# The end of the projection in a state-space and expert kernel: turn sums spread out, norms and rotation ahead of the coefficients, unread TensorE products added

## The chip, the cores and the metric

The kernel runs on one core of a Trainium2 chip. The metric is the device time of one execution in microseconds (us), taken as the median of several runs. The profile and the trace come from one further execution of the same program.

## The reference

The input x holds 8 sequences of 512 tokens with 128 features. It is normalised once, and two branches are added to it:

```python
xn = _layernorm(x)
x = x + attn(xn) + ffn(xn)

# attn, 4 heads of 64, state 128, chunks
proj = u @ W_in          # split into z, x, Bg, Cg, dd_dt, dd_A, trap, angles
a = minimum(-softplus(dd_A), -A_FLOOR); dt = softplus(dd_dt + dt_bias); adt = a * dt
theta = cumsum(angles[..., None, :] * dt[..., None], axis=1)
K = rope(rmsnorm(Bg) + B_bias, theta); Q = rope(rmsnorm(Cg) + C_bias, theta)
beta = sigmoid(trap)
g1 = beta * dt; g2 = (1 - beta) * exp(adt) * dt_prev
# then, chunk by chunk: scores Q K^T with decays, times x, plus the carried state;
# y = (y + D x) * silu(z);  attn = y @ W_out

# ffn: 8 experts, top 2 of a router, exact gelu, weighted sum
```

The change touches the code between `proj` and the first chunk: `dt`, `adt`, `theta` with its sine and cosine, `beta` and `1 - beta`, the two norms, the routing to experts, and the coefficients that the chunks read.

## The kernel before, in words

Every engine has its own instruction stream, written out by hand, and the streams meet only at semaphores (`wait_ge`). An engine never passes an instruction that waits, so the order of a stream is part of the schedule. `after(n)` is a wait of VectorE for step n of the counter `small`; `rstep` is the same for the routing's counter `route`.

The program has these stages. First comes the projection of 32 tiles of 128 tokens (8 sequences n = 0 to 7, four tiles each). Then comes the stage of the change. Then a recurrence over the 16 chunks of sequences 0 to 3, then the experts (39 blocks of rows), then the recurrence over the other 16 chunks.

In the stage of the change, by engine:

- VectorE (L916 to L1128) first makes `dt` and `adt` by a chain of small steps (L916 to L952, a series for softplus), then `beta` and `omega` as 1 plus an exponential (L955, L956), inverted later (L1006, L1007). Between them stands the routing: the best two experts of each token (`top`, L977 to L981), then their counts and places (L1025 to L1067), ending in `sidx` (L1069), which GpSimd's scattering transfers read. Interleaved are eight calls of `reduce_turns(n)` (L1001), which take the whole turns off the angles of sequence n. Then follow the coefficients (L1079 to L1095, steps up to N_SMALL = 40), and the first chunk's bias (`add_bias`, L1108) and rotation (`rotate`, L1118 to L1124).
- TensorE waits for `adt`, makes its running sums (L1303, L1304) and the transpose of `ell` (L1306), then the running sums of angles `theta(n)` (L1312, L1314) in banks 0 and 1 by turns, each after `reduce_turns(n - 2)` has freed its bank. Among them are the routing sums (L1320, L1321) and the shifted `omega` (L1324, L1325). Then come the output half of the first tile's projection (`zx`), `keep_busy`, which issues products into bank 1 that nothing reads, the first transposes (L1344) and the first scores (L1352).
- ScalarE rounds the turns (`turns(n)`, L627), makes sine and cosine (`sine_cosine(n)`, L632 to L636), then the first chunk's norms (L655, L656 into `bcn`), the exponentials of the decays (L650), `zx_out` (L661, L662) and `kq_out` (L666, L667), and the second chunk's norms. `turns(n + 2)` follows `sine_cosine(n)`.
- GpSimd makes the products of angles and `dt` (L423), then masks (L437) and scattering transfers (L442, twelve after the first mask, four after each of the next).

`kq` holds the angles and turns in this stage and the rotated K and Q afterwards, so the first bias may be written only once all `theta(n)` are done, and the second once all sines are. `em` is shared by the routing and the exponentials.

## Time and profile before

| what | value |
|---|---|
| timed runs | median 485.58 us, 485.46 to 487.63 us (3 runs) |
| profiled execution, its time | 487.39 us |
| profiled execution, its span | 485.6 us |
| busy: TensorE, VectorE, ScalarE, GpSimd | 77%, 84%, 72%, 51% of the span |
| TensorE's mean granted clock | 0.954 of full |

All times of the trace count from the start of the span. Engines are named as in the profile: PE is TensorE's matmuls, PEld its weight loads, DVE is VectorE, ACT is ScalarE, POOL is GpSimd. A row of an engine's order in time gives the start, the time from the first start to the last end, the line and its tiles (`kq<-bcn,rowp` writes kq and reads bcn and rowp), how many instructions it merges (x2) and, in brackets, how long the engine was idle before it and who released it. Neighbouring instructions of one engine overlap a little.

### The profile page before, as it was taken

The page shows a single profiled execution, that of the slowest core. Times are in us where ns is not written, and L with a number is a line of the kernel's source. Part 1 is how long each engine was busy: PE and PEld are TensorE (multiplying, and loading weights), DVE is VectorE, ACT ScalarE, POOL GpSimd, SP SyncE. Part 2 cuts the span into 40 slices and gives each one's busy share as a digit, 9 for nine tenths or more (in the row PEclk, how much of TensorE's full clock was granted, in tenths as well). Part 3 has the DMA queues.
Part 4 walks back from the last instruction along what each step waited for, and adds up shares of the span by engine and source line. Part 5 has one row for each costly group of instructions (what it writes and reads, how often), then busy time and mean ns, then how long its engine had stood idle before and what let it go on. Part 6 is the DMA issues. An engine that isn't in the chain of part 4 may idle for free.

```text
span 485.6 us, 10494 instructions
## 1 busy us (share of the span) xinstructions
PE 376.1 (77%) x2991; PEld 305.0 (63%) x2991; DVE 408.6 (84%) x981; ACT 350.9 (72%) x1055; POOL 248.6 (51%) x303
## 2 busy tenths in 40 slices
PE   1578457777887887785989999999968797687875
PEld 1356335456776776664667777777757586576764
DVE  3878898867998988975799899989998979789995
ACT  2667717856879789767777777777768768578686
POOL 6345235478677666704077768666775652101100
PEclk9999859988999999989789999999999889999999
DMA  8940014112222412028233433343296978321420
GB/s 230 353 162 0 1 53 169 55 51 88 68 72 83 124 61 60 29 70 123 50 77 86 95 88 86 89 95 89 64 302 101 167 103 146 67 67 43 76 56 23
DMA packets 70294, 46.42 MB, mean 96 GB/s; under 512 B 36464, under 2 KB 59776, under 8 KB 70240
## 3 DMA queue, kind: packets, MB, share of 16 engines
q1 hardware_dynamic: 56896, 31.84, 25.4%
q0 software_dynamic: 13056, 13.65, 13.1%
q8 instruction: 27, 0.44, 0.4%
q10 hardware_dynamic: 288, 0.27, 0.3%
q14 instruction: 27, 0.22, 0.2%
HBM read 23.60 MB, written 17.01 MB: 84 GB/s over the span
## 4 chain that ended last, share of the span: by engine, by line
DVE 38%; PE 32%; ACT 14%; issue 10%; SPq 3%; DMA 2%; DVEq 0%; ACTq 0%
DVE hh L1222 6%; PE bank L1352 5%; DVE hh L1220 4%; PE bank L1445 3%; PE bank L1344 3%; ACT xc L687 3%; PE bank L1375 2%; DVE kq L1108 2%; DVE mm L1151 2%; PE bank L1406 2%; ACT y L700 2%; DVE yg L1182 2%; PE bank L1400 2%; PE bank L1426 2%; ACT hf L752 2%
## 5 line engine op out<-in xcount | busy, mean ns | idle before, releaser
L532 POOL DMA_INDIRECT results_by_token<-el,shift x70 | 74.2, 1060 | 43.1 <-DVE el L1232 29.1
L442 POOL DMA_INDIRECT rows_by_expert<-x_all,sidx x64 | 67.0, 1047 | 17.7 <-issue 17.4
L752 ACT ACTIVATE hf<-bank,bu 128x256 f32<-128x256 f32 x156 | 62.0, 476 | 11.1 <-PE bank L1428 7.0
L437 POOL TENSOR_SCALAR_AFFINE_SELECT ee<-el 128x512 f32<-128x512 f32 x32 | 24.6, 770 | 83.3 <-ACT em L650 83.1
L1445 PE MATMUL bank<-proj,hh 128*128 x312 | 58.5, 275 | 7.8 <-DVE hh L1222 5.7
L1222 DVE TENSOR_TENSOR hh<-hf,hh 128x512 f16<-128x512 f32 x78 | 55.3, 710 | 2.7
L1446 PE MATMUL bank<-proj,hh 128*128 x312 | 56.0, 220 | 0.0
L1352 PE MATMUL bank<-kqt 128*128 128x128 f32 x264 | 39.9, 297 | 12.3 <-ACT kqt L666 9.8
L1426 PE MATMUL bank<-rp,x_all 128*128 128x256 f16 x156 | 44.3, 284 | 5.1 <-DMA rp<-rows_by_expert 5.0
L1344 PE MATMUL bank<-ident,kq 128*128 128x128 f32 x264 | 36.3, 282 | 14.7 <-DVE kq L1124 14.7
L1108 DVE TENSOR_TENSOR kq<-bcn,rowp 128x512 f32<-128x512 f32 x66 | 43.3, 696 | 4.5 <-ACT bcn L656 4.5
L1352 PEld LDWEIGHTS bank<-kqt 128*128 128x128 f32 x264 | 34.3, 203 | 19.5 <-ACT kqt L666 16.5
L1427 PE MATMUL bank<-rp,x_all 128*128 128x256 f16 x156 | 44.2, 283 | 0.0
L1428 PE MATMUL bank<-rp,x_all 128*128 128x256 f16 x156 | 44.1, 283 | 0.0
L1220 DVE CAST hh<-hf 128x512 f16<-128x512 f32 x78 | 34.0, 436 | 11.4 <-ACT hf L752 10.5
L1445 PEld LDWEIGHTS bank<-proj,hh 128*128 128x128 f16 x312 | 30.6, 98 | 19.4 <-issue 16.0
L650 ACT ACTIVATE em<-ee,nell 128x128 f32<-128x128 f32 x132 | 42.4, 403 | 0.0
L1344 PEld LDWEIGHTS bank<-ident,kq 128*128 128x128 f32 x264 | 30.0, 147 | 17.8 <-DVE kq L1124 17.8
L1266 PE MATMUL bank<-wh,xh 128*128 128x316 f16 (+1 forms) x97 | 31.9, 329 | 9.5 <-ACT xh L566 3.1
L1392 PEld LDWEIGHTS bank<-xg,mm 128*128 128x128 f32 x256 | 34.4, 196 | 6.3 <-DVE mm L1151 1.5
L687 ACT ACTIVATE xc<-xs_raw,coef 128x64 f32<-128x64 f32 x128 | 34.0, 347 | 0.0
L700 ACT ACTIVATE y<-bank,expell 128x64 f32<-128x64 f32 x96 | 22.2, 314 | 15.6 <-PE bank L1375 15.6
(294 smaller groups left out, 1093.8 us busy)
## 6 DMA issues: line engine op xcount, KB each, us to landing
el<-ell_rows SPq DMA_DIRECT2D x36, 256.0 KB, 4.1
rows_by_expert<-cs SPq DMA_DIRECT2D x1, 5280.0 KB, 19.2
x_all<-x SPq DMA_DIRECT2D x16, 256.0 KB, 6.3
x_all<-results_by_token POOLq DMA_DIRECT2D x16, 256.0 KB, 6.2
out<-cs SPq DMA_DIRECT2D x8, 256.0 KB, 2.3
rp<-rows_by_expert SPq DMA_TRANSPOSE x78
results_by_token<-el,shift POOLq DMA_INDIRECT x70
rows_by_expert<-x_all,sidx POOLq DMA_INDIRECT x64
```

The source lines that it names most:

```text
L442: pool.indirect_dma_start(xg32, bass.IndirectOffsetOnAxis(ap=sidx[:, 2 * t + k:2 * t + k + 1], axis=0), rows32[:, t, :], None).then_inc(sc ...
L532: pool.indirect_dma_start(yt_dram, bass.IndirectOffsetOnAxis(ap=yidx[:, 2 * n + t:2 * n + t + 1], axis=0), result_home(n, t), None).then_i ...
L687: a = sc.activation(xc[:, j % 2, c], xs_raw[:, j % 2, c], ACT.Copy, scale=coef[:, bass.ds(i * (TB * NH) + (j * NH + h), 1)])
L752: g = sc.activation(hf[:, half, c * RB:(c + 1) * RB], up_banks[par][half][:, c * RB:(c + 1) * RB], ACT.Gelu, bias=bu[:, 2 * half + c:][:, ...
L1108: s = v.tensor_tensor(k4[:, q], bcn[:, q * P:(q + 1) * P].unsqueeze(1).to_broadcast([P, NH, P]), b4[:, q], ALU.add)
L1220: v.tensor_copy(h, f).then_inc(S["h_hi"], 1)
L1222: v.tensor_tensor(l, f, h, ALU.subtract).then_inc(S["h_lo"], 1)
L1344: m = te.transpose(bank[2 + q][:, h * P:(h + 1) * P], kq[:, par, (q * NH + h) * P:(q * NH + h + 1) * P], ident[:, :])
L1352: m = te.matmul(bank[4][:, h * P:(h + 1) * P], kqt[:, 0, h * P:(h + 1) * P], kqt[:, 1, h * P:(h + 1) * P], start=True, stop=True)
L1426: te.matmul(ps, w_hi, xgt[:, r, 0, :], start=True, stop=False)
L1445: te.matmul(ps, h, w[:, bass.ds(e2, 2 * P)], start=(c == 0), stop=False)
L1446: te.matmul(ps[:, 0:P], l, w[:, bass.ds(e2, P)], start=False, stop=False)
```

## The change

In the order of the streams:

- ScalarE no longer makes `exp(trap)`. VectorE inverts `beta` alone and makes `omega` as 1 minus it.
- `reduce_turns` keeps its eight calls, at other places among VectorE's steps.
- VectorE does the first chunk's bias and rotation right after the routing and ahead of the coefficients. The bias waits for all `theta(n)` (`theta_mm`) and the rotation for the first cosine, and no longer for all cosines.
- ScalarE does the first chunk's norms between `sine_cosine(5)` and `sine_cosine(6)`, after step 30 (the end of the inverse roots), and the second chunk's norms right behind the sines and the first bias. `kq_out(0)` comes before `zx_out(0, 0)`, and only the latter waits for step 40.
- TensorE issues eight more unread products when step 11 of `small` is done (L937), ahead of the sums of `adt`. `zx` waits for seven reductions and not eight.

```diff
-N_Q8, N_SS, N_DT, N_DECE, N_SMALL = 2, 6, 21, 22, 40
+N_Q8, N_SS, N_SERIES, N_DT, N_DECE, N_ROOT, N_SMALL = 2, 6, 11, 21, 22, 30, 40
...
-            sc.activation(omega[:, 0:TH].rearrange("p (t h) -> p t h", h=NH), trap, ACT.Exp).then_inc(S["small_act"], 1)
...
-            for n in range(B):
-                sine_cosine(n)
-                if n + 2 < B:
-                    turns(n + 2)
-
...
-            act.wait_ge(S["small"], N_SMALL)
-            norms(lambda c: slice(c, c + P), r_bc[:, 0, 0:1], r_bc[:, 1, 0:1])
+            for n in range(B):
+                sine_cosine(n)
+                if n + 2 < B:
+                    turns(n + 2)
+                if n == 5:
+                    act.wait_ge(S["small"], N_ROOT)
+                    norms(lambda c: slice(c, c + P), r_bc[:, 0, 0:1], r_bc[:, 1, 0:1])
+            act.wait_ge(S["kq_biased"], 2)
+            norms(lambda c: slice(NP1 + c, NP1 + c + P), r_bc[:, 0, 1:2], r_bc[:, 1, 1:2])
             act.wait_ge(S["e_masked"], 1)
             act.wait_ge(S["route"], R_ALL)
             exps(0, lambda h: slice(h, h + 1))
+            kq_out(0)
+            act.wait_ge(S["small"], N_SMALL)
             zx_out(0, 0)
-            kq_out(0)
-            act.wait_ge(S["kq_biased"], 2)
-            norms(lambda c: slice(NP1 + c, NP1 + c + P), r_bc[:, 0, 1:2], r_bc[:, 1, 1:2])
...
             v.tensor_scalar(beta[:, 0:TH], beta[:, 0:TH], 1.0, None, ALU.add).then_inc(S["om_shift"], 1)
-            v.tensor_scalar(omega[:, 0:TH], omega[:, 0:TH], 1.0, None, ALU.add).then_inc(S["om_shift"], 1)
...
             reduce_turns(0)
 
+            dve.wait_ge(S["om_shift"], 2)
+            v.reciprocal(beta[:, 0:TH], beta[:, 0:TH]).then_inc(S["om_shift"], 1)
             dve.wait_ge(S["om_shift"], 3)
-            v.reciprocal(omega[:, 0:TH], omega[:, 0:TH]).then_inc(S["om_shift"], 1)
-            v.reciprocal(beta[:, 0:TH], beta[:, 0:TH]).then_inc(S["om_shift"], 1)
+            v.tensor_scalar(omega[:, 0:TH], beta[:, 0:TH], -1.0, 1.0, ALU.mult, ALU.add).then_inc(S["om_shift"], 1)
             reduce_turns(1)
...
+            reduce_turns(2)
             rstep(v.memset(reset[:, :], 1.0))
...
             rstep(v.tensor_tensor_scan(upto[:, :], reset[:, :], cnt[:, :], 0.0, ALU.mult, ALU.add))
-            reduce_turns(2)
-            dve.wait_ge(S["small_act"], 4)
+            reduce_turns(3)
+            dve.wait_ge(S["small_act"], 3)
             n = step(v.reciprocal(r_bc[:, :, :], r_t[:, :, :]))
...
             n = step(v.tensor_tensor(r_bc[:, :, :], r_bc[:, :, :], r_t[:, :, :], ALU.mult))
-            after(n)
+            assert n == N_ROOT
+            after(n)
+            reduce_turns(4)
...
+            reduce_turns(5)
             te_ = rp[:, :, :].rearrange("p a n -> p (a n)")[:, 0:XBPAD * NE].rearrange("p (s e) -> p s e", e=NE)
...
-            reduce_turns(3)
             rstep(v.tensor_reduce(ts_, te_, AX_X, ALU.add))
...
             rstep(v.tensor_tensor(cnt[:, :], upto[:, :], cnt[:, :], ALU.subtract))
-            reduce_turns(4)
+            reduce_turns(6)
...
             for k, oh in enumerate((oh1, oh2)):
-                reduce_turns(5 + k)
                 rstep(v.tensor_tensor(tmp, oh, lg2, ALU.mult))
                 rstep(v.tensor_reduce(slot[:, 0:T, k], tmp, AX_X, ALU.add))
+                if k == 0:
+                    reduce_turns(7)
...
-            reduce_turns(7)
-
...
+            dve.wait_ge(S["theta_mm"], B + 2)
+            add_bias(0, 0)
+            dve.wait_ge(S["cos_made"], 2)
+            rotate(slice(0, 2 * P), 0, 0)
+
...
             assert n == N_SMALL
             dve.wait_ge(S["cos_made"], B + 1)
-            add_bias(0, 0)
-            rotate(slice(0, 2 * P), 0, 0)
...
+            def keep_busy(n):
+
+                for _ in range(n):
+                    te.matmul(bank[1][:, :], xh[:, 0:P], wh[:, 0:512], start=True, stop=True)
+
+            pe.wait_ge(S["small"], N_SERIES)
+            keep_busy(8)
             pe.wait_ge(S["om_shift"], 1)
...
-            pe.wait_ge(S["reduced"], B)
+            pe.wait_ge(S["reduced"], B - 1)
             pe.wait_ge(S["proj_out"], T)
             zx(slice(0, P))
+            pe.wait_ge(S["reduced"], B)
             keep_busy(8)
```

The coefficients' lines (L1072 to L1097) are moved as a block behind the new bias and rotation; the other waits for `small_act` and `om_shift` count one or two less, for the instructions that are gone.

## Rows read from the trace of the kernel before

**Rows 1.** The profile's page, part 1: busy time, share of span, instructions.

```profile
PE 376.1 (77%) x2991; PEld 305.0 (63%) x2991; DVE 408.6 (84%) x981; ACT 350.9 (72%) x1055; POOL 248.6 (51%) x303
```

**Rows 2.** Stretches: start:end length, busy (x) PE PEld DVE ACT POOL, PEclk, DMA, GB/s.

```profile
73.00:97.50 24.50, 18.24 (x72) 11.11 (x71) 20.53 (x55) 19.37 (x35) 13.14 (x28) 1.00 0.31 109
```

**Rows 3.** VectorE's waits, 66 to 105: total us, times, longest.

```profile
DVE kq L1001 <- ACT sz L627: 0.7, 2, 0.4
DVE kq L1001 <- ACT xg L627: 0.6, 1, 0.6
```

**Rows 4.** VectorE in order of time: start us, us [idle before].

```profile
64.77 0.22 DVE L948 TENSOR_SCALAR el<-el 128x128 f32<-128x128 f32 x1
...
65.58 0.44 DVE L956 TENSOR_SCALAR omega<-omega 128x128 f32<-128x128 f32 x1
...
72.37 0.56 DVE L994 TENSOR_TENSOR mm<-em 128x256 f32<-128x256 f32 x1
...
73.57 0.94 DVE L1006 RECIPROCAL omega<-omega 128x128 f32<-128x128 f32 x1
74.43 0.89 DVE L1007 RECIPROCAL beta<-beta 128x128 f32<-128x128 f32 x1
...
77.47 0.29 DVE L1020 TENSOR_TENSOR gg<-bank,beta 128x128 f32<-128x128 f32 x1 [0.58 <-PE bank L1325]
...
94.04 0.30 DVE L1079 TENSOR_TENSOR u<-proj,r_bc 128x128 f32<-128x128 f32 x1
...
97.52 1.29 DVE L1108 TENSOR_TENSOR kq<-bcn,rowp 128x512 f32<-128x512 f32 x2 [0.87 <-ACT bcn L656]
...
104.69 1.37 DVE L1108 TENSOR_TENSOR kq<-bcn,rowp 128x512 f32<-128x512 f32 x2 [3.62 <-ACT bcn L656]
```

**Rows 5.** ScalarE in order of time: start us, us.

```profile
90.64 0.58 ACT L627 ACTIVATE xg<-bank 128x512 f32<-128x512 f32 x1
...
92.83 0.58 ACT L627 ACTIVATE sz<-bank 128x512 f32<-128x512 f32 x1
...
96.71 0.39 ACT L655 ACTIVATE bcn<-proj,r_bc 128x128 f32<-128x128 f32 x1
```

**Rows 6.** Chain that ended last, in order of time: start us, us, what.

```profile
60.95 0.43 DVE el L940
...
65.37 0.80 PE bank L1303 x2
...
67.42 1.71 PE bank L1312 x2
69.13 2.56 PE bank L1314 x6
...
73.97 0.43 PE bank L1320 x2
...
75.69 1.30 PE bank L1314 x6
...
98.87 2.55 PE bank L1332 x6
```

**Rows 7.** Table of stretches again, for the granted clock (PEclk, columns as rows 2).

```profile
58.20:71.80 13.60, 6.07 (x14) 3.96 (x15) 12.81 (x30) 3.82 (x11) 3.39 (x9) 0.50 0.06 22
...
99.10:102.50 3.40, 3.40 (x13) 1.96 (x12) 1.94 (x6) 1.40 (x6) 2.54 (x3) 0.50 0.13 45
...
112.80:116.20 3.40, 3.40 (x18) 3.40 (x18) 2.21 (x5) 1.45 (x6) 2.78 (x4) 0.50 0.22 72
...
109.50:112.70 3.20, 1.48 (x11) 1.14 (x11) 3.20 (x8) 1.68 (x6) 2.70 (x4) 1.00 0.24 84
```

**Rows 8.** GpSimd's second mask of the loop; ScalarE's exponentials that read it.

```profile
109.85 0.87 POOL L437 TENSOR_SCALAR_AFFINE_SELECT ee<-el 128x512 f32<-128x512 f32 x1
...
122.05 1.28 ACT L650 ACTIVATE em<-ee,nell 128x128 f32<-128x128 f32 x4
```

**Rows 9.** TensorE in order of time: the second chunk's transposes.

```profile
110.29 1.09 PE L1344 MATMUL bank<-ident,kq 128*128 128x128 f32 x8 [0.85 <-DVE kq L1124]
```

57 lines of the change are left out of this document (27 added, 30 removed).

## The prediction

> **What bounds the kernel now.** I read the views in this order. The page's shares come first [rows 1]: VectorE is the busiest engine, but its 84% is a mean over stages. Next is the table of stretches. In the one that the change is about, from the end of the projection to the first chunk of the recurrence, VectorE is busy 20.5 of 24.5 us, and TensorE, ScalarE and GpSimd all less [rows 2]. VectorE's waits and its own order in time show what breaks it up [rows 3, 4]: 0.58 us for TensorE ahead of L1020, 1.3 us ahead of the reductions of L1001, then 0.87 us ahead of the first chunk's bias and 3.62 us ahead of the second's (both L1108, both for the norms on ScalarE). The reader is to see that from 65 to 105 us VectorE either works or waits for something that was itself late because VectorE had ordered its work badly: once it is fed, ScalarE makes a sine and cosine every 2.19 us (L627 at 90.64 and 92.83 [rows 5]), but its last pieces come late, since L1001 was handed out in bunches. The chain of waits gives TensorE's prices [rows 6], and the granted clock of a few stretches tells which of them are low-clock prices [rows 7]. Behind the stage stands a loop over 16 chunks, then the experts, then 16 more chunks, each started by semaphores of the one before. I found no transfer there that starts by itself at a fixed time: what this stage saves, the rest starts earlier by.
>
> **The change part by part.** All is summed to one point: the start of the second chunk's bias, 104.69 us [rows 4]. From there on both kernels issue the same things in the same order.
>
> (a) *omega by subtraction.* Removed: one exponential on ScalarE (hidden, its engine idles before 66 us), and on VectorE L956 and the reciprocal L1006. A busy time overlaps the next by some 0.08 us (L1006 starts 73.57, L1007 74.43: 0.86 us for a busy 0.94), so they cost 0.36 and 0.86 us. Added: one multiply-add of 128x128. Its bounds are L948 (0.22) and L956 (0.44, with GpSimd at work beside it); I take 0.25, as GpSimd rests at that moment, plus the wait's step, which is inside that figure. Gain 0.36 + 0.86 - 0.25 = 0.97 us, between 0.8 and 1.0.
>
> (b) *Eight unread products at step 11 of the chain.* They have no reader, so they can only help by the clock or hurt by being in the queue. Step 11 has ended when L940 starts, at 60.95. A product took 2.55/6 = 0.425 us at the low clock (L1332 at 98.87), so eight end at about 64.4, and the first real product starts at 65.37 [rows 6]: 1 us of room, cost nothing. The benefit: the clock is at its half level (1.2 GHz) from 58.2 to 71.8 [rows 7]; it rose 6.4 us after the work that began at 65.37, and in another place (low for 99.1 to 102.5) some 3.7 us after the work that began at 98.87. By these two, a start at 60.95 lets it rise between 64.6 and 67.4. Then the sum of angles n = 0 (L1312 and L1314), which starts at 67.4 or a little earlier, takes 2.16 us, as n = 2 did from 73.97 + 2 x 0.43 (two pairs of routing products) to 75.69 + 1.30, and not 1.71 + 2.56 = 4.27 [rows 6], and n = 1 ends at 71.5 instead of 73.97. VectorE meets this only at L1020. With (a) it would be there at 77.47 - 0.58 - 0.97 = 75.9. TensorE: the routing products start when L994 ends (72.93 - 0.36 = 72.6, instead of behind n = 1 at 73.97), 0.86 us; n = 2, 2.16 us; the shift products and the step to L1020 77.47 - 76.99 = 0.48 us: 76.1. So 0.58 us of waiting shrinks to about 0.2: gain 0.35 us. If the clock does not rise early, TensorE serves L1020 at 77.47 as before, and (a)'s 0.97 us is lost in that wait too: then (a) and (b) together give nothing, 1.3 us less.
>
> (c) *Reductions spread out.* No instruction is added or taken; VectorE's work from L1020 to the last reduction stays 15.3 us (94.04 - 77.47, less 1.29 us of waits [rows 3]). What must hold is that each n is ready when VectorE comes to it. With L1020 at 76.1 it comes at 77.4, 79.6, 81.8, 84.3, 87.0 and 89.6 for n = 2 to 7. ScalarE starts its first sine when the first reduction ends (72.6 + 0.6), behind one table load; at one n per 2.19 us it has the rounded turns ready at 76.7, 78.9, 81.1, 83.3, 85.5 and 87.8. The smallest room is about 0.7 us, so all 1.29 us of waits go: gain 1.29 us, between 0.3 (if ScalarE comes a little over that room late at every turn) and 1.3. TensorE needs 2.16 us per n and follows.
>
> (d) *Norms, bias and rotation ahead of the coefficients.* Before, 94.04 to 104.69 is 10.65 us: coefficients 2.6 (to 96.65, where the wait before 97.52 begins), wait 0.87, bias and rotation 3.56, wait 3.62 [rows 4]. After: bias and rotation 3.56, coefficients 2.6, no wait if the norms are there. The first norms run on ScalarE behind sine 5, by 88.5; VectorE asks at 91.5. The second norms wait for the first bias (92.8) and end at 93.5; VectorE asks at 97.6. Gain 0.87 + 3.62 = 4.49 us. What waits behind the norms on ScalarE is sine 6 and 7, later by 0.6 us (ended 92, asked for at 95 or after). Behind the second wait stand four exponentials with one table load (to 96.0) and then the copies of the first transposes, which TensorE delivers at 96.2: no delay. The norms, a Copy, ran straight behind a Sin before [rows 5], so moving them between two sines brings no load. What is late next: the copy of zx waits for step 40 (97.6) and ends at 98.3, and VectorE wants it at 98.9, behind the bias. First scores: TensorE ends them at 98.5, wanted at 99.9. The transfers out of GpSimd follow sidx (L1069), which comes only 1.6 us earlier: GpSimd's next mask (109.85 [rows 8]) comes at about 108.3, while the exponentials that read it, at 122.05, move to 115: the room shrinks from 11 us to 6 and stays positive; GpSimd then wins about 0.9 us per chunk.
>
> (e) *The first output products released one reduction earlier* and 0.36 us from (a) ahead of them: hidden, nothing.
>
> **The sum:** 0.97 + 0.35 + 1.29 + 4.49 = 7.1 us. Against the profiled execution's own time: 487.39 - 7.1 = 480.3 us (its span is 485.6, with 1.8 us around it). That execution is 1.8 us over the median of the three timed runs (485.46, 485.58, 487.63), near their upper end, so for the median I forecast 485.58 - 7.0 = **478.6 us**.
>
> **A place where row and rule meet.** After its products end at 109.4, TensorE does only transposes in the stretch 109.5 to 112.7 (1.48 us of 3.2 busy), and the clock then was half for 112.8 to 116.2 [rows 7]. The changed kernel has a like stretch: products to 94.1, transposes at 95.1 to 96.2. The Trainium skill (TensorE: Matmul & The Clock Gate, Part 4: PE-mode transpose) says that a transpose does not count as busy in the same way; by that rule the clock falls there whatever else is right. Its price, worked out from rows, is rival 2.
>
> **Rivals.**
> 1. *The early products don't raise the clock in time.* For it: the work that began at 65.37 needed 6.4 us. Against: eight unbroken wide products, like those at 98.87. Gain 7.1 - 1.3 = 5.8: 479.8 us.
> 2. *The clock falls inside the first chunk.* At the low level a stretch of 3.4 us does the work of 1.7. Four plus five unread products and the scores lie between the transposes and the products of xw, which would start at about 99.8 as soon as xw is there; nothing queued ahead of them ends later than 99.6 at the full clock, so they would start 1.5 us late. Before the next transposes TensorE idled 0.85 us (L1344 at 110.29 [rows 9]), so 0.65 us come through. Before the change a like stretch is low from 99.1 to 102.5 [rows 7]; what it costs there is in my base. Gain 6.4: 479.2 us.
> 3. *ScalarE becomes the bound.* Two sines, the norms and the load cost it more than I take, and each reduction waits 0.3 us or more, six times: gain 7.1 - 1.8 = 5.3: 480.3 us.
> 4. *Slower: low clock elsewhere.* Everything behind the stage shifts against the chip's clock changes. Rows 7 price one low stretch at 1.7 us at most. The change pays until 7.1/1.7 = 4.2, so with five more such stretches on the path in the two recurrences and the experts it is slower (485.58 - 7.1 + 8.5 = 487.0 us), and with six by more than 0.5% (488.7 us). For it: after 112 us there are such stretches already, and their place hangs on fine timing. Against: five or six at once.
> 5. *The gain is given back behind the stage*, as GpSimd's masks or a transfer decide when the loop goes on: GpSimd starts its transfers only 1.6 us earlier, so if it binds, the gain is 1.6: 484.0 us. Against: 6 us of room.
>
> **How the numbers follow.** Forecast 0.48, rival 1 0.14, rival 2 0.20, rival 3 0.08, rival 4 0.04, rival 5 0.06. Range: downward one low stretch less on the path (1.7 us off the forecast's 478.6: 476.9, and 0.3 for the rest); upward rival 1 with the upper of the runs shown (479.8 + 2.05 = 481.9). It holds the forecast and rivals 1 to 3. A measurement of this kernel tells about 0.5%, 2.4 us, from no change. Faster by more: forecast and rivals 1 to 3, 0.90, and 0.01 of rival 5 in a mild form. Within: the other 0.05 of rival 5 and 0.01 of rival 4. Slower by more: 0.03 of rival 4.
>
> **What would show it.** omega: L956 and L1006 gone, L1020 near 76.1. Clock: full before 67.5. Reductions: VectorE without a wait between L1020 and sidx, sidx near 91.4. Order: first bias at 91.5, coefficients at 95.0, second bias at 97.6, and its distance to the end of the span as before (381 us). It would be wrong if VectorE waits for the norms or turns over 0.5 us, if the second bias comes at 97.6 and the end does not follow, or if the clock has more low stretches after 105 us than before.

## The result, and the profile after

The kernel before takes 487.09 us (median of 20 runs, 482.17 to 492.3) and the changed kernel 482.30 us (20 runs, 477.54 to 485.77). The ratio is 0.990, with an interval of 0.987 to 0.993, so the change gains 1.0%; the medians are 4.8 us apart. The forecast was 478.6 us, in a range of 476.6 to 481.9: the time lies 0.4 us above that range. Two things make up the 3.7 us between forecast and time. The three runs that the forecast started from had a median of 485.58 us, and 20 runs have one that is 1.5 us higher; and the gain is 4.8 us where 7.0 was forecast, 2.2 us less.

The profiled execution of the changed kernel is one of its slowest (485.02 us, span 483.2), so a second execution of the same kernel, *again* (span 479.0), stands beside it wherever a length is compared. Executions also differ in the time up to the series' reciprocal (L931), which starts 55.0 to 58.9 us after the start of the span, in both kernels alike. I therefore count the stage from the start of that reciprocal. In the three executions it starts at 57.92 (before), 55.17 (after) and 56.38 us (again). Below, "before", "after" and the names in italics stand for the profiled execution of that kernel.

Page, part 1, of after and then of again (as [rows 1]): busy time, share, instructions.

```profile
PE 383.7 (79%) x2999; PEld 310.1 (64%) x2999; DVE 411.8 (85%) x980; ACT 350.6 (73%) x1054; POOL 248.8 (51%) x303
```

```profile
PE 378.5 (79%) x2999; PEld 304.2 (63%) x2999; DVE 413.1 (86%) x980; ACT 351.1 (73%) x1054; POOL 248.1 (52%) x303
```

TensorE has its eight products more, ScalarE and VectorE one instruction less. But VectorE is busy 3.2 to 4.5 us longer than before (408.6 us), though it has a reciprocal of 0.9 us fewer. That doesn't come from the change's own instructions, and is the first sign of what follows.

VectorE of after, in order of time (as [rows 4]):

```profile
71.32 0.23 DVE L1007 TENSOR_SCALAR omega<-beta 128x128 f32<-128x128 f32 x1
...
72.09 0.69 DVE L1000 SCALAR_TENSOR_TENSOR kq<-sz,bank 128x512 f32<-128x512 f32 x1 [0.54 <-ACT sz L626]
...
74.93 0.29 DVE L1020 TENSOR_TENSOR gg<-bank,beta 128x128 f32<-128x128 f32 x1 [0.99 <-PE bank L1333]
...
90.07 0.20 DVE L1073 CAST sidx<-slot 128x64 int32<-128x64 f32 x1
90.18 1.72 DVE L1080 TENSOR_TENSOR kq<-bcn,rowp 128x512 f32<-128x512 f32 x2
...
94.15 0.28 DVE L1110 TENSOR_TENSOR u<-proj,r_bc 128x128 f32<-128x128 f32 x1
...
96.78 1.29 DVE L1080 TENSOR_TENSOR kq<-bcn,rowp 128x512 f32<-128x512 f32 x2
```

The last row is the second chunk's bias, the point to which the prediction summed. It starts 41.61 us behind the reciprocal, where before it took 46.77 (104.69 - 57.92). The waits ahead of the reductions behind L1020 and ahead of both biases [rows 3, 4] are gone. What is left is a wait of 0.99 us at L1020, and a new one of 0.54 us at the reduction ahead of it. In *again*:

```profile
74.87 0.29 DVE L1020 TENSOR_TENSOR gg<-bank,beta 128x128 f32<-128x128 f32 x1 [0.36 <-PE bank L1333]
...
90.02 0.20 DVE L1073 CAST sidx<-slot 128x64 int32<-128x64 f32 x1
90.13 1.72 DVE L1080 TENSOR_TENSOR kq<-bcn,rowp 128x512 f32<-128x512 f32 x2
...
96.73 1.29 DVE L1080 TENSOR_TENSOR kq<-bcn,rowp 128x512 f32<-128x512 f32 x2
98.94 0.68 DVE L1152 TENSOR_TENSOR mm<-bank,em 128x512 f32<-128x512 f32 x1
```

the stage takes 40.35 us: 0.36 us of waiting at L1020 and no other. So the stage gains 5.2 us in one execution and 6.4 in the other. The low-clock stretches (as [rows 7]; the granted clock is the eighth column) tell them apart, 55.8 to 69.4 in after, and 57.3 to 67.5 in again:

```profile
55.80:69.40 13.60, 10.02 (x22) 5.03 (x23) 12.74 (x31) 3.63 (x11) 3.75 (x10) 0.50 0.14 33
```

```profile
57.30:67.50 10.20, 6.91 (x16) 3.03 (x17) 9.58 (x23) 2.69 (x8) 3.37 (x8) 0.50 0.02 6
```

In after the clock rose 14.2 us behind the reciprocal, too late for the first sum of angles, which the chain of after shows at its low-clock price, 1.71 and 2.56 us, as before [rows 6]. In again it rose after 11.1 us.

```profile
64.67 1.71 PE bank L1320 x2
66.38 2.56 PE bank L1322 x6
68.94 1.18 PE bank L1320 x2
70.12 1.30 PE bank L1322 x6
```

Behind the stage the gain shrinks. From the second bias to the end of the span it was 380.9 us (before, 485.6 - 104.69); in after it is 386.4 and in again 382.3 (479.0 - 96.73). By the prediction it should have stayed 381. Two executions of one kernel differ by 4.1 us there, so one can't settle 1 us, and the experiments deal with that.

### The profile page after: what moved, and what is told of

It reads as the page before. It is cut to its first block, busy times and chain, and to the rows that moved or that the text cites. A ratio compares the mean times of both kernels' runs of the same rounds, so it can differ in the third digit from the quotient of the medians.

```text
span 483.2 us, 10511 instructions
## 1 busy us (share of the span) xinstructions
PE 383.7 (79%) x2999; PEld 310.1 (64%) x2999; DVE 411.8 (85%) x980; ACT 350.6 (73%) x1054; POOL 248.8 (51%) x303
## 4 chain that ended last, share of the span: by engine, by line
PE 38%; DVE 36%; ACT 12%; issue 9%; SPq 3%; DMA 1%; ACTq 0%; DVEq 0%
PE bank L1355 6%; PE bank L1449 5%; DVE hh L1223 4%; PE bank L1347 3%; ACT xc L687 3%; PE bank L1430 2%; DVE kq L1080 2%; DVE hh L1221 2%; PE bank L1379 2%; PE bank L1450 2%; PE bank L1432 2%; PE bank L1431 2%; PE bank L1410 2%; DVE mm L1152 2%; ACT y L700 2%
## 5 line engine op out<-in xcount | busy, mean ns | idle before, releaser
L532 POOL DMA_INDIRECT results_by_token<-el,shift x70 | 76.0, 1086 | 42.9 <-DVE el L1233 27.0
L1449 PE MATMUL bank<-proj,hh 128*128 x312 | 59.4, 277 | 9.1 <-DVE hh L1223 6.8
L1450 PE MATMUL bank<-proj,hh 128*128 x312 | 56.8, 222 | 0.0
L1355 PE MATMUL bank<-kqt 128*128 128x128 f32 x264 | 41.6, 306 | 12.0 <-ACT kqt L660 9.4
L1430 PE MATMUL bank<-rp,x_all 128*128 128x256 f16 x156 | 43.6, 279 | 6.3 <-DMA rp<-rows_by_expert 6.0
L1355 PEld LDWEIGHTS bank<-kqt 128*128 128x128 f32 x264 | 35.8, 211 | 18.9 <-ACT kqt L660 15.6
L1431 PE MATMUL bank<-rp,x_all 128*128 128x256 f16 x156 | 43.4, 278 | 0.0
L1432 PE MATMUL bank<-rp,x_all 128*128 128x256 f16 x156 | 43.4, 278 | 0.0
```

The source lines that it names most:

```text
L532: pool.indirect_dma_start(yt_dram, bass.IndirectOffsetOnAxis(ap=yidx[:, 2 * n + t:2 * n + t + 1], axis=0), result_home(n, t), None).then_i ...
L1355: m = te.matmul(bank[4][:, h * P:(h + 1) * P], kqt[:, 0, h * P:(h + 1) * P], kqt[:, 1, h * P:(h + 1) * P], start=True, stop=True)
L1430: te.matmul(ps, w_hi, xgt[:, r, 0, :], start=True, stop=False)
L1431: te.matmul(ps, w_hi, xgt[:, r, 1, :], start=False, stop=False)
L1432: m = te.matmul(ps, w_lo, xgt[:, r, 0, :], start=False, stop=True)
L1449: te.matmul(ps, h, w[:, bass.ds(e2, 2 * P)], start=(c == 0), stop=False)
```

## The experiments

All stage numbers are counted from the reciprocal's start. "To the 13th product" is the time from the first to the 13th instruction that multiplies scores and decays (mm, L1151 before, L1152 after), which spans twelve chunks of the first recurrence and ends before the experts begin. Of each kernel one execution was profiled, so the last three columns are single readings.

| kernel | time, us | ratio to before, interval | stage | to the 13th product | second bias to end |
|---|---|---|---|---|---|
| before (profile ahead of the prediction) | 487.09 | 1 | 46.77 | 87.5 | 380.9 |
| before_a | 484.49 (one run) | | 47.76 | 85.9 | 378.9 |
| after | 482.30 | 0.990, 0.987 to 0.993 | 41.61 | 89.9 | 386.4 |
| again | 480.70 | 0.985, 0.981 to 0.990 | 40.35 | 87.6 | 382.3 |
| no_early | 482.31 | 0.987, 0.983 to 0.992 | 41.24 | 87.7 | 383.8 |
| early_16 | 480.89 | 0.985, 0.979 to 0.990 | 40.42 | 90.0 | 383.0 |
| late_sidx | 483.38 | 0.989, 0.985 to 0.993 | 40.34 | 88.3 | 384.2 |
| omega_undone | 481.51 | 0.990, 0.987 to 0.994 | 41.47 | 89.9 | 383.0 |
| reduce_undone | 483.24 | 0.993, 0.988 to 0.997 | 43.99 | 88.8 | 380.5 |
| order_undone | 483.22 | 0.990, 0.985 to 0.995 | 45.29 | 86.5 | 379.4 |
| before_16 | 485.56 | 0.995, 0.991 to 0.999 | 47.28 | 85.9 | 377.1 |
| before_first8 | 482.59 | 0.992, 0.988 to 0.995 | 46.53 | 85.4 | 377.2 |
| before_first16 | 489.05 | 1.004, 1.001 to 1.008 | 46.74 | 87.5 | 380.4 |
| changed_first8 | 476.27 | 0.978, 0.973 to 0.982 | 40.41 | 86.4 | 379.4 |
| few_first | 477.66 | 0.982, 0.978 to 0.985 | 41.56 | 86.4 | 379.5 |
| changed_first16 | 482.75 | 0.986, 0.978 to 0.994 | 40.39 | 88.9 | 383.6 |

Each ratio is to runs of the kernel before on the same chip, whose median was 486.6 to 488.0 us.

**First question: what does each part give?** *again* is the changed kernel unchanged.

> The changed kernel as it is, to be timed beside the others on one chip. The stage from the start of the series' reciprocal (L931) to the start of the second chunk's bias took 46.77 us before and 41.61 us in the first profile after. Theory A (the stage gains what its own rows say, 5.2 us, and behind it only the place of the low-clock stretches varies from run to run): the stage is 41.6 again within 0.5 us, and the timed gain over the kernel before is 4 to 6 us. Theory B (the change itself brings more low-clock stretches behind the stage): the distance from the second bias to the end is again near 386 us and not 381, with 3 low-clock stretches more than before, and the timed gain is under 4 us.

It took 480.7 us, 7.3 less than the kernel before beside it, with the stage at 40.35 us and 382.3 us from the second bias to the end: neither theory's numbers.

*no_early* leaves the eight early products out:

```diff
-            pe.wait_ge(S["small"], N_SERIES)
-            keep_busy(8)
```

> The changed kernel without the eight early unread products at step 11. If they raise the clock in time (the forecast), the stage grows by 1.3 us or more and the kernel is 1.3 us slower than the changed one. If they don't (rival 1, and what the first profile after suggests, where the clock rose only behind the sums of n = 0): the stage stays at 41.6 within 0.4 us, and the time is that of the changed kernel within what can be told.

The stage is 41.24 us and the wait at L1020 is back; the clock was low from 56.8 to 70.5, 13.6 us behind the reciprocal. Against *again* the eight products are worth 0.9 us of stage. Against *after*, where the clock came late too, they are worth nothing: that stage is 0.4 us longer than this one. Between the times (482.31 and 480.70 us) the intervals overlap. *early_16* puts sixteen, from an earlier step:

```diff
-            pe.wait_ge(S["small"], N_SERIES)
-            keep_busy(8)
+            pe.wait_ge(S["small"], 7)
+            keep_busy(16)
```

> The changed kernel with 16 unread products from step 7 on (7.5 us ahead of the first sums) in place of 8 from step 11. If the early clock is what the forecast lacked: the clock is full when the sums of n = 0 start, they take 2.2 us and not 4.3, VectorE's wait ahead of the second reduction (0.54) goes and the one ahead of L1020 (0.99) shrinks to 0.3 or less, and the stage is 40.1 to 40.4 us, 1.2 to 1.5 us less than with 8. If the clock has nothing to do with it: 41.6 us.

Its clock was low only from 54.7 to 58.1, and the stage is 40.42 us, the same as in *again*. So once the clock is up in time, more of it brings nothing. Sixteen don't make sure of it either: *few_first*, with the same sixteen, had low stretches from 59.4 and from 66.3, and its stage took 41.56 us.

*late_sidx* moves the cast of sidx behind the first bias, to keep GpSimd's first mask off it. In the changed kernel that bias takes 1.72 us instead of 1.29, and GpSimd's mask runs beside it.

```diff
-            v.tensor_copy(sidx...).then_inc(S["sidx_made"], 1)
             add_bias(0, 0)
+            v.tensor_copy(sidx...).then_inc(S["sidx_made"], 1)
```

> The changed kernel with the cast that lets GpSimd start its mask and transfers (sidx) put behind the first chunk's bias. In the changed kernel that bias took 1.82 us to the next instruction (90.18 to 92.00) against 1.33 before, with GpSimd's mask at work from 90.42. If the two disturb each other: the bias takes 1.3 us again and the stage is 0.4 us shorter (41.2), less whatever the mask now costs the rotation behind it. If the longer bias has another cause: it takes 1.8 us again and the stage stays at 41.6.

The bias is 1.29 us again, but the next instruction that meets the mask, L1090, takes 0.85 instead of 0.42. The stage is 40.34 us: the collision has moved and nothing is won.

The next three start from early_16 and undo one part each. *order_undone* puts the coefficients ahead of the first bias again, and ScalarE's norms, exponentials and copies in their old order:

```diff
-                if n == 5:
-                    act.wait_ge(S["small"], N_ROOT)
-                    norms(lambda c: slice(c, c + P), r_bc[:, 0, 0:1], r_bc[:, 1, 0:1])
...
+            act.wait_ge(S["small"], N_SMALL)
+            norms(lambda c: slice(c, c + P), r_bc[:, 0, 0:1], r_bc[:, 1, 0:1])
```

> The kernel with 16 early products (its clock is full from the start of the sums on: stage 40.4 us), with one part of the change undone: coefficients ahead of the first bias, and ScalarE's norms, exponentials and copies in the old order. The forecast priced this part at 4.49 us (waits of 0.87 and 3.62 ahead of the two biases). If right: the two waits are back and the stage is 44.9 us. With the first bias free of GpSimd's mask again it may be 0.4 less. Rival (the spread reductions alone bring ScalarE's norms forward, and the order gives little): under 42.5 us.

VectorE's two biases in order of time:

```profile
93.74 1.29 DVE L1078 TENSOR_TENSOR kq<-bcn,rowp 128x512 f32<-128x512 f32 x2 [0.86 <-ACT bcn L650]
...
101.34 1.29 DVE L1078 TENSOR_TENSOR kq<-bcn,rowp 128x512 f32<-128x512 f32 x2 [4.04 <-ACT bcn L650]
```

The two waits of rows 4 (0.87 and 3.62) are back, as 0.86 and 4.04, and the stage is 4.87 us longer than that of early_16. The second wait depends on the clock. It is 2.95 us in before_a and before_16, which have no low-clock stretch beside it; 3.6 us in before, before_first8 and before_first16, with one from about 99 to 102; and 4.04 here, with a low clock from 94.3 to 101.1.

*reduce_undone* (from early_16) puts reductions 2 to 7 back at their old places. Some of the moves:

```diff
-            reduce_turns(3)
+            reduce_turns(2)
             dve.wait_ge(S["small_act"], 3)
...
-            reduce_turns(5)
...
+            reduce_turns(3)
             rstep(v.tensor_reduce(ts_, te_, AX_X, ALU.add))
...
+                reduce_turns(5 + k)
                 rstep(v.tensor_tensor(tmp, oh, lg2, ALU.mult))
...
-                if k == 0:
-                    reduce_turns(7)
...
+            reduce_turns(7)
```

> The kernel with 16 early products (stage 40.4 us), with the eight reductions at their old places. The forecast priced this part at 1.29 us of VectorE's waits ahead of reductions 5 to 7. If right: 41.7 us. Rival: the new order, in which the first bias asks for the norms right behind the routing, needs the reductions early much more than the old order did, as ScalarE's norms now stand behind turns 7 and ahead of sines 6 and 7: then a wait for the norms appears ahead of the first bias and the stage is 42.5 us or more.

```profile
90.67 0.69 DVE L1000 SCALAR_TENSOR_TENSOR kq<-sz,bank 128x512 f32<-128x512 f32 x1 [1.78 <-ACT sz L626]
...
92.85 0.69 DVE L1000 SCALAR_TENSOR_TENSOR kq<-xg,bank 128x512 f32<-128x512 f32 x1 [0.62 <-ACT xg L626]
...
94.98 0.69 DVE L1000 SCALAR_TENSOR_TENSOR kq<-sz,bank 128x512 f32<-128x512 f32 x1 [0.39 <-ACT sz L626]
```

The stage is 3.57 us longer, as long as the rival had it, but without the rival's cause: VectorE did not wait for the norms. 1.14 us of it lies before the end of the wait at L1020, where the clock was low again (65.2 to 72.0). The other 2.4 are the three waits (2.79 us), less 0.43 us because the first bias is back at 1.29, clear of the mask. The first wait was 1.78 us and not the 0.28 that it is in before [rows 3]. *before_a*, a second execution of the kernel before, shows the same 1.79, and both had a low-clock stretch beside it (85.7 to 89.1 and 83.8 to 87.2), where the profile before had none.

> The kernel before, once more, for its parts. First profile: 57.9 us to the reciprocal, 46.77 us of stage, 380.9 us from the second bias to the end. The five profiles of changed kernels had 382.3 to 389 us behind the second bias. Theory A (the part behind the stage only varies): here it is above 381, in 382 to 388 us, and the stage 46 to 46.8. Theory B (the change lengthens what follows): 381 again within 0.7 us.

Its stage was 47.76 us against 46.77, and its distance to the end 378.9 us, shorter than either theory had. The other profiles with the old places agree: before_16, low from 83.1 to 89.9, waited 1.84 us there, and before_first8 and before_first16, not low there, 0.28 and 0.27. So the old places of the reductions cost 1.3 us without a low stretch beside them, and 2.8 with one.

*omega_undone* (from early_16) makes omega with its own exponential and reciprocal again.

```diff
+            sc.activation(omega..., trap, ACT.Exp).then_inc(S["small_act"], 1)
...
+            v.tensor_scalar(omega[:, 0:TH], omega[:, 0:TH], 1.0, None, ALU.add)...
+            v.reciprocal(omega[:, 0:TH], omega[:, 0:TH])...
-            v.tensor_scalar(omega[:, 0:TH], beta[:, 0:TH], -1.0, 1.0, ALU.mult, ALU.add)...
```

> The kernel with 16 early products, with omega made as before: its exponential on ScalarE, its own 1 plus and its own reciprocal on VectorE. All else of the change stays. The prediction's step: VectorE's chain is 0.36 + 0.86 - 0.25 = 0.97 us longer up to L1020 if TensorE isn't what it waits for there. With the early clock VectorE waited 0.36 us at that place, so of the 0.97 us 0.6 us come through: second bias 41.0 us behind the start of the series' reciprocal instead of 40.4. Rival: all 0.97 us come through (41.4), because TensorE's routing products wait for VectorE's L994, which the longer chain moves too. Rival: nothing, if the slack of the reductions behind it takes it up (40.4).

The stage is 41.47 us, 1.05 longer. VectorE no longer waits 0.36 us at L1020, so its chain up to there grew by 1.4 us. Of that the part's own instructions are 0.91: 0.36 for 1 plus omega, and 0.55 for the inverses (1.67 us from the first reciprocal to the next reduction, 1.12 in early_16). The other 0.5 lies in neighbours that took longer in this execution, L1014 for one with 0.42 us against 0.19; what lengthened them is not shown.

*before_16* gives the sixteen products to the kernel before, and nothing else:

> The kernel before with nothing but 16 unread products from step 7 on. In the old order VectorE met the low clock only in a wait of 0.58 us ahead of L1020, as it is busy with its own chain in front of it. So the full clock should give at most 0.58 us there, and up to 0.7 us more if the later low stretch (99.1 to 102.5) stays away: stage 45.5 to 46.3 us instead of 46.77, and a time 0.5 to 1.2 us under the kernel before, less than can be told. Rival (the clock is most of what the change gives): 44.8 us or less.

The wait at L1020 was gone, but a reduction waited 1.84 us behind it: the stage took 47.28 us, within what two executions of the kernel before show. The ratio says 0.5% faster. The 2.5 us of that are not in the stage, and I can't name their place. The mean granted clock of its ten timed executions was 0.957, and 0.950 in the 25 of the kernel before beside it.

**Second question: where does the gain go behind the stage?** With twelve transfers behind the first mask, the kernels with an early second bias lie at 382.3 to 386.4 us to the end (reduce_undone, less early, 380.5), those with the old order at 377.1 to 380.9. Up to the 13th product the new order takes 87.6 to 90.0, the old one 85.9 to 87.5. I looked at VectorE and GpSimd there. In *again*:

```profile
106.88 0.86 DVE L1092 TENSOR_TENSOR rp<-kq,cs 128x256 f32<-128x256 f32 x1
107.67 0.85 DVE L1093 TENSOR_TENSOR rp<-kq,cs 128x256 f32<-128x256 f32 x1
...
112.54 0.94 DVE L1144 TENSOR_TENSOR xw<-xs_raw,ge 128x256 f32<-128x256 f32 x1
113.41 0.85 DVE L1145 TENSOR_TENSOR xg<-xs_raw,gg 128x256 f32<-128x256 f32 x1
...
118.57 2.16 DVE L1080 TENSOR_TENSOR kq<-bcn,rowp 128x512 f32<-128x512 f32 x2
```

```profile
107.48 0.76 POOL L437 TENSOR_SCALAR_AFFINE_SELECT ee<-el 128x512 f32<-128x512 f32 x1
...
113.20 0.77 POOL L437 TENSOR_SCALAR_AFFINE_SELECT ee<-el 128x512 f32<-128x512 f32 x1
...
119.11 1.06 POOL L437 TENSOR_SCALAR_AFFINE_SELECT ee<-el 128x512 f32<-128x512 f32 x1
```

```profile
111.89 1.28 ACT L644 ACTIVATE em<-ee,nell 128x128 f32<-128x128 f32 x4
```

The last row is ScalarE's exponential that reads the mask of 107.48. The reader is to see three collisions. A VectorE instruction that reads two tensors from SBUF takes 0.42 us, and the two that lie at a GpSimd mask take 0.85 to 0.94 each. The bias, 1.29 us, takes 2.16. The masks, 0.63 to 0.65 us when alone, take 0.76 to 1.06. The Trainium skill (GPSIMD Engine Reference, Specifications) says that GpSimd shares its SBUF interfaces with VectorE, with contention against VectorE instructions that have two SBUF inputs; these rows agree. (GpSimd's recorded starts are rough: the first of a pair often begins a little before the mask.)

The masks lie there because GpSimd is late. Its mask of 107.48 starts 10.8 us behind the second bias (96.73). Before it was 5.2 us (109.85 [rows 8] behind 104.69). GpSimd starts when sidx is made, and that came 1.3 us earlier counted from the reciprocal, while the chunks began 6.4 us earlier; twelve transfers stand between. After that a mask and four transfers take 5.7 to 6.3 us of GpSimd's time (107.48, 113.20, 119.11, 125.44) against 7.3 for a chunk (87.6/12). So its masks slide over VectorE's instructions until GpSimd has caught up and a mask waits for the exponential, which fixes its place. Counting from the first mask behind sidx, the fourth was the first to wait so in before, the sixth in before_a, and the ninth in again. Up to the 13th product VectorE's slowed instructions, each against the usual length of its kind, cost 1.4 us (3 instructions, before) and 2.1 us (4, before_a); in after they cost 4.5 (10), in again 5.9 us (13). That is still a correlation.

*few_first* and *changed_first8* take the lag away: eight instead of twelve transfers behind the first mask, from early_16 and from the changed kernel. The later ones move back by one mask.

```diff
-FIRST_SENT = 12
+FIRST_SENT = 8
...
-                elif n < 6:
+                elif n < 7:
                     send(0, FIRST_SENT + 4 * (n - 1), FIRST_SENT + 4 * n)
-                if n == 6:
+                if n == 7:
...
-                if 6 <= n < 14:
-                    send(1, 4 * (n - 6), 4 * (n - 5))
-                elif n == 14:
+                if 7 <= n < 15:
+                    send(1, 4 * (n - 7), 4 * (n - 6))
+                elif n == 15:
```

> The kernel with 16 early products, and GpSimd sends 8 instead of 12 scattering transfers behind its first mask (four per mask after it, so that the second set of transfers and the first expert's piece move back by one mask). Nothing is left out. Theory of the lag: in the changed kernel GpSimd's masks fall behind because twelve transfers stand ahead of the second mask while the chunks begin 6 us earlier, and the late masks then lie beside VectorE's instructions with two inputs, each making the other slower. Four transfers less (about 1.35 us each) bring the second mask 5.4 us forward. Expected: the second chunk begins 7.5 to 7.9 us behind the first and not 8.4 to 8.6, the first mask that waits for ScalarE is one of the first four and not the ninth, VectorE loses under 3 us to slowed instructions in the 96 us behind the second bias and not 4.5 to 6, and the distance from the second bias to the end falls by 1.5 to 3.5 us, to 379.5 to 381.5 us; the time falls by as much below the kernel with 16 early products, near 478.5 us where the kernel before takes 488. Rival, clock: the lost time is the low-clock stretches' own, which fall where they fall; then the distance stays at 382 to 386. Rival, transfers: the transfers come later as a whole, and the experts wait for the last of them; then the distance grows by up to a mask's turn, 7.5 us, in front of the experts.

> The changed kernel with its 8 early products, and GpSimd sends 8 instead of 12 transfers behind its first mask. Theory of the lag: as with 16 early products, the loss behind the stage goes: second chunk 7.5 to 7.9 us behind the first, distance from the second bias to the end 378.5 to 380.5 us in place of 382.3 to 386.4; the stage is 40.4 to 41.6 us by whether the clock rises in time. Time 477.5 to 479.5 us where the kernel before takes 487 to 488; that is the 7 us of the forecast. Rival, chance: the shorter distance of the kernel that sent 8 came from where its low-clock stretches fell; then the distance lies anywhere from 379 to 386 and the time is that of the changed kernel, 480.7 to 482.3 us.

GpSimd and VectorE of changed_first8:

```profile
103.88 0.65 POOL L437 TENSOR_SCALAR_AFFINE_SELECT ee<-el 128x512 f32<-128x512 f32 x1
...
109.46 0.79 POOL L437 TENSOR_SCALAR_AFFINE_SELECT ee<-el 128x512 f32<-128x512 f32 x1
...
115.41 0.65 POOL L437 TENSOR_SCALAR_AFFINE_SELECT ee<-el 128x512 f32<-128x512 f32 x1
```

```profile
98.35 1.29 DVE L1080 TENSOR_TENSOR kq<-bcn,rowp 128x512 f32<-128x512 f32 x2
100.56 0.68 DVE L1152 TENSOR_TENSOR mm<-bank,em 128x512 f32<-128x512 f32 x1
...
114.16 0.42 DVE L1144 TENSOR_TENSOR xw<-xs_raw,ge 128x256 f32<-128x256 f32 x1
114.49 0.42 DVE L1145 TENSOR_TENSOR xg<-xs_raw,gg 128x256 f32<-128x256 f32 x1
114.87 0.69 DVE L1152 TENSOR_TENSOR mm<-bank,em 128x512 f32<-128x512 f32 x1
...
186.97 0.69 DVE L1152 TENSOR_TENSOR mm<-bank,em 128x512 f32<-128x512 f32 x1 [0.31 <-PE bank L1355]
```

The mask is 5.5 us behind the second bias (5.2 in before, 6.3 in before_a). xw and xg are back at 0.42. The third product with the scores stands 14.3 us behind the first (114.87 - 100.56), where again and after need 15.2. To the 13th it takes 86.4 us, with a low-clock stretch from 156.3 to 159.7 in it; *again* needed 87.6 with none. The slowed instructions cost 1.9 us (5 of them), VectorE's busy time in the whole span is 409.7 us against 413.1 in again, and the distance to the end is 379.4 us. The profile of few_first has the same numbers (1.9 us, 86.4, 379.5). GpSimd waited for exponentials in 12 masks, 1.1 us each:

```profile
POOL ee L437 <- ACT em L644: 12.9, 12, 2.0
```

In again there were 8 such waits (columns: total us, times, longest; the longest, 5.3 us, is that of the last mask of this recurrence, and before and before_a have it too):

```profile
POOL ee L437 <- ACT em L644: 11.6, 8, 5.3
```

changed_first8 is the fastest kernel of the study, 476.27 us, a ratio of 0.978 (0.973 to 0.982).

*before_first16* makes the lag in the kernel before, which keeps its stage:

```diff
-FIRST_SENT = 12
+FIRST_SENT = 16
...
-                elif n < 6:
+                elif n < 5:
```

> The kernel before, with GpSimd sending 16 instead of 12 transfers behind its first mask and none behind its sixth. The stage itself is as before. Theory of the lag: GpSimd comes 5.4 us later to the second mask, as in the changed kernel relative to its chunks, so the same loss appears without the change: second chunk 8.4 to 8.6 us behind the first instead of 7.5, VectorE loses 4 us or more to slowed instructions in place of 1.4 to 3, and the distance from the second bias to the end grows from 379 to 381 to 383 us; the time is 1 to 3 us over the kernel before, ratio 1.002 to 1.006. Rival, clock: the distance stays 377 to 381 and the ratio is 1.00, within 0.3%.

```profile
119.02 1.29 DVE L1108 TENSOR_TENSOR kq<-bcn,rowp 128x512 f32<-128x512 f32 x2
...
120.55 0.42 DVE L1143 TENSOR_TENSOR xw<-xs_raw,ge 128x256 f32<-128x256 f32 x1
120.89 1.26 DVE L1144 TENSOR_TENSOR xg<-xs_raw,gg 128x256 f32<-128x256 f32 x1
...
126.57 2.15 DVE L1108 TENSOR_TENSOR kq<-bcn,rowp 128x512 f32<-128x512 f32 x2
```

The stage is as before, 46.74 us. The same pattern appears: xg at 1.26, a bias at 2.15, eight slowed instructions with 4.0 us, and VectorE's busy time is 411.6 us against 408.6 and 409.1 in before and before_a. The first and the 13th product with the scores, here and then in before_a:

```profile
106.95 0.68 DVE L1151 TENSOR_TENSOR mm<-bank,em 128x512 f32<-128x512 f32 x1
...
194.40 0.69 DVE L1151 TENSOR_TENSOR mm<-bank,em 128x512 f32<-128x512 f32 x1 [0.31 <-PE bank L1352]
```

```profile
105.92 0.68 DVE L1151 TENSOR_TENSOR mm<-bank,em 128x512 f32<-128x512 f32 x1
...
191.84 0.69 DVE L1151 TENSOR_TENSOR mm<-bank,em 128x512 f32<-128x512 f32 x1 [0.32 <-PE bank L1352]
```

That is 87.5 us against 85.9 (and 85.4 in before_first8), with no low-clock stretch in between in any of the three. (The profile before has 87.5 as well, but with the stretch of 112.8 [rows 7] in it.) Chunk by chunk it follows *again*: both are 0.8 to 0.9 us behind before_a at the third product and 1.5 to 1.6 from the sixth to the 13th (again 1.7). The time is 0.4% longer than before (0.1 to 0.8%). So in these profiles a lag alone costs 1.6 us, with no part of the change present, and the times go the same way.

*before_first8* and *changed_first16* ask if it is the change that makes the lag matter, and if more lag costs more:

> The kernel before, with 8 instead of 12 transfers behind the first mask. Nothing else differs. Theory of the lag as the change's own cost: before the change GpSimd had caught up by the fifth mask and lost VectorE only 1.4 to 3 us, so there is little to win: 0 to 1 us, ratio 0.998 to 1.000. Rival, an improvement of its own: sending fewer at first helps whatever the stage does, as much as it helped the changed kernel: 3 us, ratio 0.993 to 0.995, and then the change's own worth is again only 5 us of the 7.1.

> The changed kernel with 16 instead of 12 transfers behind the first mask. Theory of the lag: GpSimd comes another 5.4 us later, its masks bind or lie beside VectorE's instructions for more chunks, and the distance from the second bias to the end grows by 1 to 6 us over the changed kernel's 382.3 to 386.4: 385 to 390 us, and the time is 484 to 488 us. Rival: the loss is bounded, since a lag of either size only shifts which instructions meet; then the distance stays at 382 to 386 and the time at 481 to 482.5 us.

before_first8 is 0.8% faster than before (0.5 to 1.2%): what its rival forecast, and more. To the 13th product it gains 0.5 us on before_a, in the trace; slowed instructions cost it 0.5 us. So sending fewer first is an improvement of its own, and by the times as large without the change (0.8%) as with it (0.8% against again). The times therefore don't show that the lag is a cost of the change; what shows it is the traces, up to the 13th product. changed_first16 takes 88.9 us to the 13th product, 2.5 more than changed_first8, both with one low stretch in it, and with 383.6 us to the end lies within what the changed kernel shows. More lag is no worse than the lag there was.

**Is it the clock?** (rival 4) Behind the second bias the clock was low for 38.3 us in after, 25.7 in again, and 31.4 to 36.0 in early_16, no_early, late_sidx and omega_undone, against 28.1 in before and 23.9 in before_a. After and again are one kernel, and 12.6 us more of low clock go with 4.1 us more of distance. By that price, an estimate, low clock makes up some 2.5 of the 3.9 us by which these six profiles exceed the two of before. So the distances to the end can't be laid to the lag alone. But the profiles of before are not typical in this. The mean granted clock was 0.954 in both, and 0.950 on average in the 69 timed executions of the kernel before that stand beside the runs; the 26 of the changed kernel (after and again) had 0.956. Over the whole span the change brings no more low clock in the times, but some 6 us less, and about as much is gone from its stage (10 us on average in the five profiles with eight early products, 17 in before and before_a). So behind the stage the timed executions of the two kernels had about as much of it, as far as these means tell.

## Why the prediction was wrong, step by step

**(a) omega, 0.97 us: right.** Its own instructions are 0.91 us by the traces. That undoing it cost 1.05 us of stage is luck in part: 0.36 us went into the wait at L1020, and neighbours took 0.5 us longer. The new multiply-add took 0.23 us, 0.25 forecast.

**(b) Eight early products: right in its mechanism, but not in every execution.** Where the clock rose in time, the wait at L1020 was 0.36 us and the stage 40.4. Where it didn't, it was 0.99, and 0.54 more ahead of it, and the stage 41.6. The forecast had taken the first as good as sure (rival 1 had 0.14) and had put the wait at 0.2. The rise in *again* came 11.1 us behind the reciprocal, at 67.5 of its own time; the forecast, counted so, had 6.7 to 9.5 (64.6 and 67.4 less 57.92). In the three other profiles with eight products it came after 6.2 (changed_first8), 6.8 (changed_first16) and 7.4 us (late_sidx), with a wait of 0.36 us at L1020 each time. So the clock was in time in four of five, and the delay ran from 6.2 to 14.2 us where the forecast had read 6.7 to 9.5 off two places of one execution. Of the eleven profiles of kernels with early products, three (after, few_first, reduce_undone) have L1020 1.1 us or more later than the six others that make omega by subtraction, with a wait of 0.98 or 0.99 us for TensorE.

**(c) Reductions, 1.29 us: right, and worth more beside a low clock.** No wait was left between L1020 and sidx in any kernel with the new places. Undone they cost 2.4 us, since the wait for the first of them depends on whether a low-clock stretch lies there (0.28 or 1.8 us).

**(d) Norms and order, 4.49 us: right.** Undone, 4.87 us. Of the 3.62 us of the second wait some 0.7 was the low clock beside it (2.95 us without), which the forecast had not set apart. VectorE waited for no norms. What was named as late next wasn't: ScalarE's copy of zx waited 0.29 us for step 40, and VectorE did not wait for it.

The sum of (a) to (d) was 7.1 us and the stage gave 6.4 (clock in time) or 5.2. One term was missing: the first bias lies beside GpSimd's first mask, and takes 0.43 us longer (1.72 for 1.29). Another 0.16 is the wait at L1020, 0.36 for a forecast 0.2. Undone one by one, the parts cost 1.05, 2.4 (3.57 with the late clock of that execution), 4.87 and 0.8 us, more than the 6.4 of all together. One execution each, with low-clock stretches at different places, can't say why.

**The distance to the end, "381 as before": this is the step that failed.** The prediction said of what stands behind the stage "what this stage saves, the rest starts earlier by", and in rival 5 gave GpSimd "6 us of room". It had seen that GpSimd starts only 1.6 us earlier (1.3 measured), and asked whether its masks would be *late for their readers*. They were not: in *again* the mask that ended at 108.24 was read at 111.89. (The room was 3.7 us and not 6, because the chunks ran without the low-clock stretches of 99.1 and 112.8 [rows 7]: that exponential starts 15.2 us behind the second bias in again and in before_a, and 17.4 in before.) But a late mask costs in another way. It slides over VectorE's instructions with two inputs, and VectorE is the busiest engine of what follows: 334.3 of the 382.3 us behind the second bias in again, 329.3 of 380.9 in before. It shows without any wait in the profile, only in longer instructions. The prediction's own rows had the price of a like meeting, with one input: 0.44 us where GpSimd was at work beside L956, and 0.22 where it wasn't [rows 4]; it used it for (a) alone. The trace of before also has a meeting of just this kind: L1124, 0.42 us at 100.66, took 0.85 at 109.38, beside the mask of 109.85 [rows 8]. "GpSimd then wins about 0.9 us per chunk" was the right thought too (measured 1.0 to 1.6), without the question of what GpSimd meets on its way.

What the lag costs up to the 13th product is shown both ways: put into the kernel before, it costs 1.6 us; taken out of the changed kernel, at least 1.2 us come back (more, as a low stretch stands against it). How the 2.2 us by which the timed gain fell short divide is an estimate from these parts: 0.7 us of the stage (the bias and the wait at L1020), 1.2 us more in an execution whose clock rises late, one of five here, and most of the rest the lag. The interval of the ratio, 3 us wide, holds other divisions too. *after*, early_16 and omega_undone lost 2.3 us more than *again* up to the 13th product, and each of them has low-clock stretches near 134 and 158 that *again* hasn't:

```profile
134.30:137.70 3.40, 2.98 (x14) 3.02 (x15) 2.10 (x6) 1.80 (x7) 2.78 (x4) 0.50 0.25 76
158.20:161.60 3.40, 3.40 (x18) 3.40 (x18) 2.64 (x8) 2.01 (x8) 2.39 (x4) 0.50 0.26 86
```

Those are rival 4 in a mild form. Whether the lag brings them on stays open: again and before_first16 have the lag without them, and order_undone and changed_first8 have one near 158 without the lag.

What stays open too: before_first8 is 4.0 us faster than before and its first recurrence shows only 0.5 to 2.1 us of that. Its timed executions also had a higher mean clock, 0.958 against 0.950; whether fewer transfers first bring that about is not shown. The times don't tell whether taking the lag away is worth more with the change than without it. By them the change is worth 0.9777/0.9917 = 0.986 of the time, some 7 us with about 3 either way, where eight transfers are sent first in both kernels, and 5 to 7 us where twelve are. Rival 3 fell: ScalarE held up no reduction behind L1020. Rival 2 fell as well: no profile of a kernel with the new order has a low-clock stretch that begins between the first transposes and the first chunk's end. Five of them have one just ahead, beside the first bias (89.9 to 93.4 in after); it cost nothing, as the way from the first to the second bias is 6.60 us with it (after) and without it (again). In after, the stretch of the transposes is this:

```profile
94.50:97.00 2.50, 2.15 (x15) 1.44 (x14) 2.22 (x10) 2.02 (x6) 1.93 (x2) 1.00 0.16 54
```

The clock is full in it and stays so. The rule on transposes that the prediction weighed (the Trainium skill, TensorE: Matmul & The Clock Gate, Part 4: PE-mode transpose) would, as the prediction read it, have had it fall; with products on both sides it did not here.

## What to carry to other kernels

When an edit moves one engine's work earlier and another engine's by less, don't only ask whether the second is in time for its readers; ask beside which instructions of the bottleneck engine its work will now lie, and price that with a slowed row of the trace. Look at the busy time of the bottleneck engine in the profile after: if it rises with no instruction added, its instructions were slowed, and no view of waits will name it. Then put the suspected cause into the old kernel by itself, and take it out of both kernels: here the second test showed that the repair helped the old kernel as much. And of a clock that must rise in time, take the delay from several executions before it is called sure.

## What the runs showed of the hardware

- Two engines slow each other without a wait. Beside a GpSimd affine select (0.63 to 0.65 us alone, 0.76 to 1.06 beside in again) a VectorE tensor-tensor of 128x256 with both inputs in SBUF goes from 0.42 us to mostly 0.66 to 0.94, and in some cases to 1.26 (before_first16) or 1.43 (changed_first16), and the 128x512 pair of the bias from 1.29 to 2.16 (again).
- Moving such a meeting doesn't remove it: in late_sidx the bias was 1.29 again, and the instruction behind it 0.85.
- The same kernel on the same input had its clock rise 11.1 or 14.2 us behind the same instruction (again and after), and so a stage of 40.4 or 41.6 us; with the transfers or sidx moved, and this code unchanged, it rose after 6.2, 6.8 and 7.4 us. Sixteen unread products in place of eight came too late as well (few_first, reduce_undone).
- In 69 timed executions of one kernel the mean granted clock lay between 0.936 and 0.964, with a mean of 0.950; both profiles of before, at 0.954, stand above that mean.
